# New engine orders, PSUM slots and VectorE/GpSimd sides in an eight-core embedding, attention and RWKV channel-mix kernel

## The edit

All five lists of `ORDER` are replaced; nothing else in the file is. The number of real units is the same. In the first 50 us TensorE gets `bias.0` ahead of `R0.0`, its list has no fills between `warm.0` and `E0.0` nor among the first score tiles, and other PSUM slots are named. Outside the tail, 16 zero products go: 7 behind `warm.0`, 4 among `M4.0` to `M0.1`, 5 later (`fill1.3@1`, `fill0.11@1`, `fill1.11@3`). The 8 of the last stage (`.16`) stay, 5 of them now behind the last real product. SyncE loads the remaining weights ahead of the rope table. GpSimd clears `qs` (`qset`) ahead of its first gather. To GpSimd move `kl0.0`, `kl0.1`, `mix0.1`, `mix0.2`, `f0.1`, `lo0.3`, `rl0.3` from VectorE and `sq0.0` from ScalarE; to VectorE move `add0.1`, `add0.3`, `lo1.1`, `al0.0`, `al1.0`, `kl0.2`, `kl1.2`, `f0.2`, `f1.2` from GpSimd, `n10.1`, `n10.2`, `n11.0` and `sq0.3` from ScalarE; ScalarE gets `n10.0`, `n11.1`, `n11.2`, `n21.2`. The diff, cut:

```diff
@@ -62,77 +62,75 @@
 ORDER = {
     "sp": (
-        "loadqkv.0 loadrope.0 loadrest.0 sh0.0 neg.0 sl0.0 mh.0 ml.0 sl1.0 sh1.0 mh.1 ml.1 yo.0 mh.2 ml.2 sl0.1 sh0.1 "
...
+        "loadqkv.0 loadrest.0 neg.0 loadrope.0 sh0.0 sl0.0 mh.0 ml.0 sh1.0 sl1.0 mh.1 ml.1 yo.0 mh.2 ml.2 sl0.1 sh0.1 yo.1 "
...
     ),
     "pe": (
-        "warm.0 fill23.0@1 fill4.0@2 fill8.0@3 fill17.0@1 E0.0@B E1.0@C h0.0@A E2.0@B E3.0@A h1.0@A E0.1@B x0.0@A E1.1@L "
-        "v0.0@C E2.1@B x1.0@A R0.0@C E3.1@L I0.0@L E0.2@B h0.1@C bias.0@A h1.1@A E1.2@C R1.0@B v1.0@A I1.0@L E3.2@B h0.2@C "
-        "x0.1@A x1.1@L E2.2@B M0.0@C M1.0@B M2.0@A h1.2@L M3.0@C M4.0@A fill25.0@1 M5.0@C fill21.0@3 M0.1@B T.0@C R0.1@A "
-        "M1.1@C I0.1@L U0.0@A M2.1@B M3.1@C U1.0@A v0.1@B M4.1@A v1.1@L M5.1@B U2.0@C U3.0@A M0.2@B T.1@C R1.1@L M1.2@C U4.0@B "
-        "M2.2@A V0.0 U5.0@B V1.0 U0.1@A M3.2@C V2.0 V3.0 M4.2@B U1.1@A M5.2@C E1.3@L U2.1@A U3.1@B T.2@C I1.1@L U4.1@A U5.1@C "
...
-        "E3.3@L M4.6@C M5.6@A U2.5@B V0.5 U3.5@C M0.7@B T.6@A v1.2@L U4.5@B U5.5@C M1.7@A p0.0@L M2.7@B M3.7@C U0.6@A V1.5 "
...
-        "V0.10 M3.12@A U0.11@C M4.12@B V1.10 V2.10 V3.10 M5.12@A M0.13@C fill0.11@1 U1.11@B T.12@A z0.1@L U2.11@C U3.11@B "
-        "fill1.11@3 U4.11@C U5.11@A M1.13@B V0.11 M2.13@C z1.1@L M3.13@A U0.12@B V1.11 V2.11 V3.11 M4.13@A U1.12@B M5.13@C "
...
-        "z0.2@L V1.15 V2.15 V3.15 Y.15@B z1.2@C fill5.16@1 Z1.3@A fill4.16@1 fill2.16@2 p0.3@B fill0.16@1 p1.3@L r0.2@B r1.2@L "
-        "z0.3@A z1.3@C fill1.16@3 k0.2@B r0.3@A k1.2@B r1.3@C k0.3@L o0.2@A k1.3@L o1.2@B o0.3@A o1.3@B "
+        "warm.0 E0.0@B E1.0@L h0.0@A E2.0@B E3.0@A h1.0@C x0.0@B E1.1@L E0.1@C v0.0@A E2.1@C x1.0@L bias.0@B R0.0@L I0.0@C "
+        "E0.2@B E3.1@L h0.1@A h1.1@L E1.2@A R1.0@B E3.2@A h0.2@C v1.0@B I1.0@C x0.1@A x1.1@L E2.2@B M0.0@C M1.0@A M2.0@B "
+        "h1.2@L M3.0@A M4.0@C M5.0@B M0.1@A R0.1@L T.0@B M3.1@B M2.1@C M1.1@A I0.1@L U0.0@A U1.0@C v0.1@B M5.1@A M4.1@C v1.1@L "
...
+        "U3.14@C U4.14@A U5.14@B p1.2@L Y.13@A U0.15@B V0.14 U2.15@A U1.15@C V1.14 V2.14 V3.14 z0.2@L U3.15@C U4.15@B U5.15@A "
+        "V0.15 Z0.3@C Y.14@B V1.15 V2.15 V3.15 Y.15@C fill0.16@1 fill5.16@1 z1.2@A Z1.3@B p0.3@L p1.3@B r0.2@L r1.2@C z0.3@B "
+        "z1.3@A k0.2@C k1.2@L fill4.16@1 r0.3@B r1.3@C o0.2@A k0.3@L k1.3@A o1.2@B o0.3@C o1.3@L fill2.16@2 fill1.16@3 "
     ),
     "act": (
-        "E1.0 E0.0 h0.0 E2.0 E3.0 wqkv.0 h1.0 x0.0 E0.1 n11.0 E1.1 E2.1 x1.0 v0.0 E3.1 hi0.0 th0.0 wrest.0 tl0.0 h0.1 "
-        "E0.2 h1.1 E1.2 n10.1 v1.0 E3.2 h0.2 x0.1 x1.1 E2.2 hi1.0 h1.2 th1.0 T.0 U0.0 U1.0 tl1.0 v0.1 v1.1 U2.0 hi0.1 "
...
+        "E0.0 E1.0 h0.0 E2.0 E3.0 wqkv.0 n10.0 h1.0 x0.0 E0.1 E1.1 E2.1 x1.0 v0.0 wrest.0 E3.1 hi0.0 E0.2 h0.1 h1.1 E1.2 tl0.0 "
+        "E3.2 th0.0 h0.2 n11.1 v1.0 x0.1 x1.1 E2.2 h1.2 hi1.0 T.0 th1.0 U0.0 U1.0 tl1.0 v0.1 hi0.1 v1.1 U2.0 T.1 U3.0 U4.0 "
...
     ),
     "dve": (
-        "idx.0 kset.0 cast.0 s10.0 n10.0 wqkv.0 s11.0 x0.0 x1.0 vset.0 R0.0 I0.0 add0.0 bias.0 lo0.0 s10.1 s11.1 R1.0 "
-        "I1.0 n11.1 wrest.0 x0.1 x1.1 M0.0 M1.0 M2.0 M3.0 M4.0 M5.0 T.0 M0.1 R0.1 M1.1 M2.1 I0.1 s10.2 M3.1 M4.1 M5.1 "
...
-        "Y.14 mix0.2 n21.2 Y.15 mm0.2 Z1.3 mm1.2 p0.3 s20.3 p1.3 s21.3 n21.3 mix0.3 mm0.3 rl0.3 mm1.3 rl1.3 kl0.3 sq0.2 "
-        "al0.2 kl1.3 al1.2 al0.3 o0.2 o1.2 al1.3 o0.3 f0.3 o1.3 f1.3 "
+        "idx.0 vset.0 kset.0 cast.0 s10.0 wqkv.0 s11.0 x0.0 n11.0 x1.0 bias.0 R0.0 I0.0 add0.0 wrest.0 lo0.0 s10.1 s11.1 n10.1 "
+        "R1.0 s10.2 I1.0 x0.1 x1.1 M0.0 M1.0 M2.0 M3.0 M4.0 M5.0 M0.1 T.0 R0.1 M1.1 M2.1 M3.1 I0.1 add0.1 M4.1 M5.1 M0.2 T.1 "
...
+        "M5.15 Y.12 f1.1 T.15 p0.2 s20.2 p1.2 Y.13 n20.2 s21.2 Z0.3 Y.14 Y.15 mm0.2 Z1.3 mm1.2 p0.3 s20.3 p1.3 s21.3 kl0.2 "
+        "n21.3 mix0.3 kl1.2 mm0.3 mm1.3 rl1.3 sq0.2 al0.2 kl0.3 kl1.3 o0.2 al1.2 f0.2 sq0.3 al0.3 o1.2 al1.3 f1.2 o0.3 f0.3 "
+        "o1.3 f1.3 "
     ),
     "pool": (
-        "gather0.0 gather1.0 gather2.0 gather3.0 gather0.1 gather1.1 gather2.1 p10.0 gather3.1 gather0.2 p11.0 gather1.2 "
-        "qset.0 gather2.2 gather3.2 hb0.0 hb1.0 hb0.1 hb1.1 p10.1 p11.1 add1.0 gather0.3 gather1.3 lo1.0 wrest.0 D0.0 "
...
-        "al1.1 D0.13 yn0.2 hb1.3 D1.13 yl0.2 yn1.2 D2.13 D3.13 yl1.2 D0.14 D1.14 p20.2 D2.14 D3.14 D0.15 p21.2 D1.15 "
-        "D2.15 D3.15 mix1.2 rl0.2 rl1.2 p20.3 p21.3 kl0.2 mix1.3 kl1.2 f0.2 f1.2 "
+        "qset.0 gather0.0 gather1.0 gather2.0 gather3.0 gather0.1 gather1.1 gather2.1 p10.0 p11.0 gather3.1 gather0.2 hb0.0 "
+        "hb1.0 gather1.2 gather3.2 gather2.2 hb0.1 p10.1 p11.1 hb1.1 gather3.3 add1.0 lo1.0 wrest.0 D0.0 gather2.3 lo0.1 "
+        "gather1.3 D1.0 D2.0 D3.0 p10.2 p11.2 D0.1 D1.1 D2.1 D3.1 add1.1 D0.2 gather0.3 D1.2 D2.2 D3.2 D0.3 D1.3 add0.2 D2.3 "
...
+        "D2.13 D3.13 yl1.2 D0.14 D1.14 D2.14 p20.2 D3.14 D0.15 p21.2 D1.15 D2.15 D3.15 mix0.2 mix1.2 rl0.2 rl1.2 p20.3 p21.3 "
+        "mix1.3 rl0.3 "
     ),
 }
```

## What the kernel has to compute

```python
h = sum(where(mask_i, table_i[local_i] @ w_i, 0) for i in range(3))      # ids >= 25000 give 0
n = layernorm(h)
q, k, v = rope(n @ wq.T + bq), rope(n @ wk.T + bk), n @ wv.T + bv        # 16 heads of 16
h = h + softmax(causal(q @ k.T / 4)) @ v @ wp.T + bp
n = layernorm(h)
prev = shift_by_one_token(n)
xr, xk = mu_r * n + (1 - mu_r) * prev, mu_k * n + (1 - mu_k) * prev
h = h + sigmoid(xr @ W_r.T) * (square(relu(xk @ W_k.T)) @ W_v.T)
```

## Baseline

| | before |
|---|---|
| time, median of 3 runs | 284.27 us (283.31 to 284.72) |
| time of the profiled execution | 283.73 us |
| its span, slowest core (core 0) | 281.3 us |
| spans of the 8 cores | 277.3 to 281.3 us |
| mean granted TensorE clock of core 0; of all cores | 0.973; 0.973 to 0.999 |
| busy TensorE (matmul) | 257.6 us, 92% |
| busy VectorE | 216.8 us, 77% |
| busy ScalarE | 167.2 us, 59% |
| busy GpSimd | 169.9 us, 60% |
| chain that ended last | TensorE 61%, VectorE 21%, GpSimd 6%, ScalarE 5%, issue 5% |

### One profiled run, no edit

The page is one execution under the profiler, slowest core; times in us unless marked ns, Lnnn a source line. Parts: engine busy times, 40 slices in busy tenths (PEclk is TensorE's granted clock), DMA queues, the critical chain, the costliest instruction groups (busy, mean ns, idle before and its releaser), DMA issues.

```text
span 281.2 us, 6014 instructions; the slowest of 8 cores (277.3 to 281.3 us)
## 1 busy us (share of the span) xinstructions
PE 257.6 (92%) x2042; PEld 170.3 (61%) x2042; DVE 216.8 (77%) x547; ACT 167.2 (59%) x262; POOL 169.9 (60%) x211
## 2 busy tenths in 40 slices
PE   8876979999999989999999999999999999978992
PEld 3555658656454554647756856666557667447892
DVE  6362527989889796798899876998994998587955
ACT  1154055414788374686669858447888767843870
POOL 4479248954568657165867258766884684846520
PEclk9999599999999977999999999999999999999998
DMA  4892154124019324213411431543143102000004
GB/s 105 206 274 69 49 138 96 52 89 138 6 41 220 65 85 169 56 42 109 137 25 25 150 111 43 133 131 105 27 157 93 57 28 77 3 1 0 2 7 143
DMA packets 19667, 24.34 MB, mean 87 GB/s; under 512 B 6853, under 2 KB 11030, under 8 KB 19638
## 3 DMA queue, kind: packets, MB, share of 16 engines
q1 hardware_dynamic: 17910, 19.65, 24.2%
q0 software_dynamic: 768, 2.75, 3.8%
q10 hardware_dynamic: 960, 1.57, 2.0%
HBM read 7.18 MB, written 2.20 MB: 33 GB/s over the span
## 4 chain that ended last, share of the span: by engine, by line
PE 61%; DVE 21%; POOL 6%; issue 5%; ACT 5%; ACTq 0%; DVEq 0%; POOLq 0%
PE ps_pv L465 10%; PE ps_L L575 5%; PE ps_L L520 4%; DVE ps_B L859 4%; DVE ps_C L859 3%; PE ps_B L451 3%; PE ps_pv L602 3%; PE ps_A L451 2%; PE ps_C L434 2%; DVE ps_A L859 2%; PE ps_L L533 2%; PE ps_L L586 2%; PE ps_C L498 2%; PE ps_A L498 2%; PE ps_B L434 2%
## 5 line engine op out<-in xcount | busy, mean ns | idle before, releaser
L1014 POOL TENSOR_SCALAR_AFFINE_SELECT probs<-probs 128x512 f32<-128x512 f32 x64 | 41.3, 655 | 46.3 <-ACT probs L653 39.6
L465 PE MATMUL ps_pv<-probs,vx 128*17 128x128 f32 (+3 forms) x512 | 44.3, 449 | 0.3 <-POOL probs L1014 0.2
L859 DVE CUSTOM_DVE_ANT_0 ps_C<-ps_C,cst 128x512 f32<-128x512 f32 (+1 forms) x52 | 31.5, 646 | 4.3 <-PE ps_C L434 4.1
L653 ACT ACTIVATE probs<-ps_A 128x1024 f32<-128x1024 f32 (+2 forms) x34 | 30.1, 885 | 7.9 <-PE ps_A L451 7.6
L653 ACT ACTIVATE probs<-ps_B 128x1024 f32<-128x1024 f32 (+2 forms) x33 | 29.3, 887 | 6.5 <-PE ps_B L451 5.6
L653 ACT ACTIVATE probs<-ps_C 128x1024 f32<-128x1024 f32 (+2 forms) x29 | 25.3, 871 | 10.9 <-PE ps_C L451 7.6
L859 DVE CUSTOM_DVE_ANT_0 ps_B<-ps_B,cst 128x512 f32<-128x512 f32 (+1 forms) x44 | 27.5, 664 | 4.2 <-PE ps_B L434 3.8
L1022 POOL DMA_INDIRECT emb<-in_table,row_id x16 | 16.8, 1050 | 11.0 <-PE ps_B L486 5.1
L465 PEld LDWEIGHTS ps_pv<-probs,vx 128*17 128x17 f32 x512 | 10.4, 97 | 17.7 <-issue 9.1
L859 DVE CUSTOM_DVE_ANT_0 ps_A<-ps_A,cst 128x384 f32<-128x384 f32 (+1 forms) x32 | 19.0, 633 | 2.4 <-PE ps_A L434 2.3
L935 DVE SCALAR_TENSOR_TENSOR rot<-ps_L,bqk,rope 128x512 f32<-128x512 f32 x20 | 14.0, 743 | 5.9 <-PE ps_L L520 4.6
(11 more groups left out here) (357 smaller groups left out, 701.5 us busy)
## 6 DMA issues: line engine op xcount, KB each, us to landing
qs<-qk_hi SPq DMA_DIRECT2D x28, 128.0 KB, 2.6
ks<-qk_hi SPq DMA_DIRECT2D x28, 128.0 KB, 2.8
ks<-qk_lo SPq DMA_DIRECT2D x14, 128.0 KB, 2.6
qs<-qk_lo SPq DMA_DIRECT2D x14, 128.0 KB, 2.6
y<-y_raw SPq DMA_DIRECT2D x48, 32.0 KB
inv_rows<-inv_dram SPq DMA_DIRECT2D x12, 128.0 KB
out_h<-gate SPq DMA_DIRECT2D x6, 256.0 KB, 2.5
probs<-in_w_qkv SPq DMA_DIRECT2D x1, 768.0 KB, 5.7
```

What stands on the lines that cost most here:

```text
L465: mm = pe.matmul(ps_pv[32 * hd:32 * hd + D + 1, P * sbk:T], vx[par][:, sbk, HG * g + hd, :], probs[sbk][:, hd % 2, hd // 2, :], start=(sbk ...
L653: act.activation(to, src, ACT.Exp, scale=SCALE).then_inc(emptied[SLOT[item, key]], 1)
L859: dve.tensor_tensor_reduce(out=src, in0=src, in1=mask[:, T - width:T], scale=1.0, scalar=LOWEST, op0=ALU.add, op1=ALU.max, accum_out=rowma ...
L1014: pool.affine_select(out=diag, in_=diag, compare_op=ALU.is_ge, fill=0.0, base=0, pattern=[[0, HG], [1, P]], channel_multiplier=-1).then_in ...
```

## Forecast, written ahead of the run

The prediction took TensorE, busy for 92% of the span, to bound the kernel. It summed 0.8 + 1.0 + 1.0 + 0.3 = 3.1 us, discounted by a quarter for new waits, and forecast 281.9 us, range 278.5 to 286.0 us.

## Timing with the edit

Faster: a run takes 2.8% less time than it did.

The changed kernel takes 276.33 us (median of 4 runs, 275.67 to 282.23), against 284.12 us before (283.31 to 284.72): the ratio is 0.972, with a 95% interval of 0.968 to 0.976. The prediction was 281.9 us, with a range from 278.5 us.

A forecast was written before the change was run, and what follows sets the result against it.

The forecast's parts named there:

- The bias product stands earlier: Head: bias product ahead of R0.0 finishes the 3.42 us of hb before h0.1 is wanted; about 1.4 us idle, counted 1.0.
- Seven zero products gone, less a late gather: Start: seven zero products behind the warm-up save 1.51 us, clearing qs first delays rows about 0.7 us; net 0.8 us.
- Half of the nine other zero products counts: Ahead of the tail: nine further zero products are worth 1.94 us but may stand in gaps; half counted, 1.0 us.
- The slow stretch stays: Head: the stretch at the lower clock was expected to stay, moved but no longer.
- The steady part gives about nothing: Steady part: TensorE idles little there, so reordering was expected to give about nothing.
- The tail gives 0.3 us: Tail, TensorE busy 12.06 of 15 us: two residual units moved from GpSimd to VectorE may save 0.3 us.

## Review

### Why the prediction was wrong

The direction was right and the size was not: 2.3 us were forecast, 7.8 us measured, and 276.33 us lies under the range. The direction was right in part by luck, as the one wait that the forecast counted on does not go by the move that it named. The main cause of the result is the head. There, two gates stood in front of one copy, ScalarE's copy of the second sequence's projection (`h0.1`), and the change opened both: the product of the bias row with the GpSimd sums that hang on it (hb), and ScalarE's own list, where the rounding of weights and six issued copies stood ahead. With both moves alone in the kernel before, it took 279.1 us, ratio 0.976 (0.967 to 0.984); with only the first 283.5 us, 0.997; with only the second 284.9 us, 0.996.

- **The bias product stands earlier, so TensorE saves about 1.4 us of waiting for hb; counted as 1.0 us.** This is the step that failed. hb did come early, but the wait had a second cause, ScalarE's list, which the prediction didn't mention: with only the bias product and its readers moved, the wait for the copy, 1.4 us on the slowest core and 1.94 us on one with the full clock, grew to 4.03 us, and nothing was won. With ScalarE's order changed as well, the first score product came 5.4 us earlier (45.0 instead of 50.5 us), as early as in the whole change. The prediction also took the one wait of 1.4 us that the chain of waits named and didn't look at the waits ahead of it (1.50 us ahead of the first rotary product, then 0.58 and 0.52 us); the bias product, 1.66 us long, now goes into the first of them. On cores with full clock, four waits of 4.54 us together became one of 0.30 us.
- **Seven zero products gone, less a late gather: 0.8 us won at the start.** The first transpose of gathered rows came 0.7 us earlier, nearly as forecast, but both parts of the sum were smaller: without the zero products and with the gather as before, it came 1.3 us earlier, not 1.5, so the late gather cost about 0.5 us. The gather itself started 1.66 us later, not 0.7, since the first of VectorE's index steps, run beside GpSimd's clearing of a 128x4096 tile, took 1.90 us and held the gather. None of this gain is seen in the whole time when the zero products alone go (next point).
- **Half of the nine other zero products counts: 1.0 us.** It was nothing, and so were the first seven. With all sixteen out of the kernel before, it took 284.3 us, ratio 1.000 (0.9965 to 1.004): idle time took their place (1.9 us became 3.2 us around the first score tiles), and the granted clock fell from 0.990 to 0.9805 on average.
- **The slow stretch stays, no longer than before.** Right: 4.7 us a core ahead of the first score product before, 3.4 us after.
- **The steady part gives about nothing.** Right: 0.4 us of 195.7, with orders and PSUM slots all new.
- **The tail gives 0.3 us.** It gave 2.0 us; with the last stage's orders alone the ratio was 0.991 (0.986 to 0.995). The prediction named two sums that move from GpSimd to VectorE, but priced the tail by the 2.9 us of idle time in one stretch of 15 us. The main wait stood behind that stretch: TensorE waited 1.36 us for the last VectorE subtraction, which ran 1.80 us beside such a GpSimd sum and 0.69 us without one.

What is left open: how the 5.5 us of the head splits within the whole change. On cores with full clock it was 3.7 to 5.3 us; with the two moves alone about 3.2 us were waits, and 2.2 us fit the shorter time at the lower clock. Nor did a run take apart what the change's other moves bring and cost in the head, where the full-clock cores gain up to 2.1 us more than with the two moves alone and the clock is lower for 3.4 us a core instead of 0.4. And which of the tail's moves counts most is open, since no kernel had the two sums, the subtractions or the zero products of the tail moved by themselves.

### What to carry to other kernels

When one instruction has two gates that end within a microsecond of each other, the trace names only the later one, and opening either was worth nothing here: ask of the waiting instruction what stands ahead of it in its own engine's list, too, before a removed wait is priced. Fillers that the busiest engine ran in its gaps bought no time when they went; real work moved into a gap did, once the second gate was open too. In a short tail, read each operation's duration against its usual one, not only the idle time of the busiest engine.

### What the runs showed of the hardware

- A VectorE subtraction of 128x512 with both operands in SBUF took 0.69 us alone and 1.80 us when a GpSimd sum of 1.28 us started 0.02 us ahead of it: 1.26 us until the sum had ended and 0.54 us after. The Trainium skill, page "SBUF — State Buffer", section "SBUF: two separate sides", says that a VectorE operation with two SBUF inputs and a GpSimd one that reads SBUF share a port pair, that the one that starts first holds it for its whole instruction, and that the other fully blocks; this trace agrees.
- An index step of VectorE, with one input, took 1.90 us beside a GpSimd MEMSET of 3.51 us that had started first, and ended 0.05 us after it; the same step took 0.17 us before, without one.
- Four copies issued by ScalarE kept it idle for 3.09 us, 0.59 to 0.99 us each, and the activations behind them waited. The Trainium skill, page "PSUM — Partial Sum Buffer", section "Engine vs sequencer instructions", says that ScalarE's queue is strictly first in, first out. For the activations this trace agrees: with only the bias product early, TensorE had finished `h0.1` by 33.1 us and hb was done at 29.6 us, but the copy, which stands behind the issues and the rounding in ScalarE's list, was made at 39.14 us. The two issues that stand behind the four rounding activations began at 37.21 us, though, ahead of three of the four, and cost no idle time.
- With all sixteen zero products out, the granted clock went from 2.4 to 1.2 GHz at 99 to 102 us on 7 of 8 cores. With them it did so on 2, and there one of the zero products had run 1.3 us ahead of the fall. So the clock fell more often without them, but no run took out a single one, and which of them counts is open. In the changed kernel, which has none in that place either, the clock fell for 3.4 us, at 94 to 97 us, on 3 of 8 cores.
